# Two filler matmuls per expert pair, six shared-expert units moved into the pair loop, and a split last pass

## The edit

Two 512-column f16 matmuls, whose result nobody reads, go ahead of the transposes of each pair from the second on. Units 10 to 15 of the shared expert move from the front of the pair loop into it, one every fourth pair, use bank pO (the inner transposes then share pC), and keep their results in SBUF instead of adding them through `sums`. The store of the last sequence's rows is issued ahead of the loads of the second half of the weight ring. Pairs 28 to 31 all go by lane 0; lane 1 ends with pair 27, and its two regions are loaded and summed before the others. In the last pass GpSimd sums two regions in three chunks of four, VectorE in the fourth.

```diff
+UNITS_AHEAD = 10
+SERIAL = 4
+LANE1 = (PAIRS - SERIAL) // 2
+ADDS = 4
+def lane(p):
+    return p % 2 if p < PAIRS - SERIAL else 0
+def turn(p):
+    return p // 2 if p < PAIRS - SERIAL else LANE1 + p - (PAIRS - SERIAL)
+def pool_adds(c):
+    return c % ADDS != ADDS - 1
...
-        TAIL = ["g0 g1", "d0 g2 d1 g3 d2 g4 d3", "", "d4", "g5 g6 d5 g7 d6 d7", "", "g8 g9 d8 g10 d9 g11 d10", "",
-                "d11 g12 g13 d12 d13 g14 g15 d14 d15"]
+        TAIL = ["g0 g1", "d0 g2 d1 g3 d2 g4", "", "d3 d4", "g5 g6 d5 d6", "", "g7 g8 d7 g9 d8 d9"]
+        UP_AT = {1 + 4 * i: UNITS_AHEAD + i for i in range(SEQS - UNITS_AHEAD)}
+        DOWN_AT = {p + 2: j for p, j in UP_AT.items()}
...
             for r in range(in_w):
                 load_pair(r, r)
+            store_x1(SEQS)
+            store_rows(SEQS)
             sp.wait_ge(s_Sm, 2 * STEPS)
             for r in range(in_w, in_w + in_d):
                 load_pair(r, r)
...
-            store_x1(SEQS)
-            store_rows(SEQS)
...
+            sp.wait_ge(s_sc[1], 16 * LANE1)
             for c in range(FINALS):
-                sp.dma_start(fin[c], regions[c]).then_inc(s_fl[c], 16)
+                sp.dma_start(fin1[c], lanes[1][c]).then_inc(s_fb[c // 4], 16)
+            sp.wait_ge(s_sc[0], 16 * (PAIRS - LANE1))
+            for c in range(FINALS):
+                sp.dma_start(fin0[c], lanes[0][c]).then_inc(s_fl[c], 16)
...
+            def keep_busy(p):
+                for _ in range(2):
+                    nc.tensor.matmul(pT[p % 2][:, :], wshh[:, 0, 0:P], x1hl[:, 0, :, :].rearrange("p c n -> p (c n)"),
+                                     start=True, stop=True)
             def transpose_tokens(p):
                 r = p % XRING
+                wait(pe, s_xgT, p - 1)
+                if p >= 1:
+                    keep_busy(p)
                 pe.wait_ge(s_gath[r], 16 * (p // XRING + 1))
-                wait(pe, s_xgT, p - 1)
...
+                if p in UP_AT:
+                    unit_gate_up(UP_AT[p])
+                if p in DOWN_AT:
+                    unit_down(DOWN_AT[p])
...
+            def first_sums(i):
+                dve.wait_ge(s_fb[i], 64)
+                if i == 0:
+                    dve.wait_ge(s_uev, SEQS)
+                for c in range(4 * i, 4 * i + 4):
+                    nc.vector.tensor_tensor(fin1[c][:, 0, :, :], fin1[c][:, 0, :, :], fin1[c][:, 1, :, :], ALU.add).then_inc(s_fr, 1)
+                for c in range(max(4 * i, UNITS_AHEAD), 4 * i + 4):
+                    dve.wait_ge(s_fr, 4 * i + 4 + max(0, 4 * i - UNITS_AHEAD))
+                    nc.vector.tensor_tensor(fin1[c][:, 0, :, :], fin1[c][:, 0, :, :], late_sh[c - UNITS_AHEAD], ALU.add).then_inc(s_fr, 1)
...
                 if p >= 2:
                     weigh(p - 2)
+                if p in UP_AT:
+                    unit_product(UP_AT[p])
+                if p >= PAIRS - 1:
+                    first_sums(p - (PAIRS - 1))
+            first_sums(FINALS // 4 - 1)
...
                 if c < FINALS:
-                    dve.wait_ge(s_fl[c], 16)
-                    nc.vector.tensor_tensor(fin[c][:, 0, :, :], fin[c][:, 0, :, :], fin[c][:, 1, :, :], ALU.add).then_inc(s_fadd, 1)
+                    if pool_adds(c):
+                        dve.wait_ge(s_fp, sum(map(pool_adds, range(c + 1))))
+                    else:
+                        dve.wait_ge(s_fl[c], 16)
+                        nc.vector.tensor_tensor(fin0[c][:, 0, :, :], fin0[c][:, 0, :, :], fin0[c][:, 1, :, :], ALU.add).then_inc(s_fr, 1)
+                        dve.wait_ge(s_fr, FINALS + SEQS - UNITS_AHEAD + c // ADDS + 1)
+                    nc.vector.tensor_tensor(fin1[c][:, 0, :, :], fin1[c][:, 0, :, :], fin0[c][:, 0, :, :], ALU.add).then_inc(s_fadd, 1)
```

More of the change, by code:

```diff
@@ L242, in block_kernel @@
         ue = [xh[:, :].bitcast(F32), xl[:, :].bitcast(F32), gt[0][:, :], gt[1][:, :]]
[L244 to L249, removed]
+        late_sh = [y32[:, :], sq[:, :]] + [a[:, :, :].rearrange("p t n -> p (t n)") for a in (v32[0], v32[1], z, xn)]
+        late_sh = [a.rearrange("p (k n) -> p k n", k=FIN) for a in late_sh]
+        CHUNK = 2 * FIN * HID
+        fin0 = []
+        for area, words in ((D1, NQ * QH * T), (Wo32, NQ * OW), (flat, 2 * PREP)):
+            fin0 += [area[:, i * CHUNK:(i + 1) * CHUNK].rearrange("p (r k n) -> p r k n", r=2, k=FIN)
+                     for i in range(words // CHUNK)]
+        fin1 = [W32[:, i * CHUNK:(i + 1) * CHUNK].rearrange("p (r k n) -> p r k n", r=2, k=FIN) for i in range(FINALS)]
+        assert len(fin0) >= FINALS
         pA, pB, pC, pO = [ctx.enter_context(nc.psum_tensor(n, [P, 512], F32)) for n in ("pA", "pB", "pC", "pO")]
         pS = ctx.enter_context(nc.psum_tensor("pS", [P, QH, 512], F32))
-        pT, pH, pHT, pDn = [pA, pS[:, 0, :]], [pB, pS[:, 1, :]], [pC, pO], [pS[:, 2, :], pS[:, 3, :]]
+        pT, pH, pHT, pDn = [pA, pS[:, 0, :]], [pB, pS[:, 1, :]], [pC, pC], [pS[:, 2, :], pS[:, 3, :]]
         pGU, pUD = [pA, pS[:, 0, :]], [pS[:, 2, :], pS[:, 3, :]]
@@ L314, in block_kernel @@
         s_fp = sem("s_fp")
+        s_fb = [sem(f"s_fb{i}") for i in range(FINALS // 4)]
+        s_fr = sem("s_fr")
         s_fadd, s_fst, s_fag = sem("s_fadd"), sem("s_fst"), sem("s_fag")
@@ L319, in block_kernel @@
         HALF = [(0, 64), (64, 128)]
-        TAIL = ["g0 g1", "d0 g2 d1 g3 d2 g4 d3", "", "d4", "g5 g6 d5 g7 d6 d7", "", "g8 g9 d8 g10 d9 g11 d10", "",
-                "d11 g12 g13 d12 d13 g14 g15 d14 d15"]
-        BY_POOL = 12
+        TAIL = ["g0 g1", "d0 g2 d1 g3 d2 g4", "", "d3 d4", "g5 g6 d5 d6", "", "g7 g8 d7 g9 d8 d9"]
+        UP_AT = {1 + 4 * i: UNITS_AHEAD + i for i in range(SEQS - UNITS_AHEAD)}
+        DOWN_AT = {p + 2: j for p, j in UP_AT.items()}
         def has(g):
@@ L380, in _ @@
                              zeros[:, :].unsqueeze(1).broadcast_to([P, TOK // P, HID])).then_inc(s_zero, 16)
+            sp.dma_start(sums[UNITS_AHEAD * T:TOK, :].rearrange("(p r) m -> p r m", p=P),
+                         zeros[:, :].unsqueeze(1).broadcast_to([P, (TOK - UNITS_AHEAD * T) // P, HID])).then_inc(s_zero, 16)
             for i, done in enumerate((s_rows, s_x1r, s_x1s)):
@@ L439, in _ @@
                 load_pair(p, p % RING)
-            regions = sums[0:REGIONS * TOK, :].rearrange("(r c p k) n -> c p r k n", r=REGIONS, p=P, k=FIN)
-            for lane in range(2):
-                sp.wait_ge(s_sc[lane], 16 * (PAIRS // 2))
+            lanes = sums[0:REGIONS * TOK, :].rearrange("(s r c p k) n -> s c p r k n", s=2, r=2, p=P, k=FIN)
+            sp.wait_ge(s_sc[1], 16 * LANE1)
             for c in range(FINALS):
-                sp.dma_start(fin[c], regions[c]).then_inc(s_fl[c], 16)
+                sp.dma_start(fin1[c], lanes[1][c]).then_inc(s_fb[c // 4], 16)
+            sp.wait_ge(s_sc[0], 16 * (PAIRS - LANE1))
+            for c in range(FINALS):
+                sp.dma_start(fin0[c], lanes[0][c]).then_inc(s_fl[c], 16)
             sp.wait_ge(s_out, 16 * FINALS)
@@ L588, in unit_gate_up @@
                     pe.wait_ge(s_x1l, SEQS)
-                wait(pe, s_uact, j - 1)
+                if j < UNITS_AHEAD:
+                    wait(pe, s_uact, j - 1)
+                    bank = pGU[j % 2]
+                else:
+                    pe.wait_ge(s_uev, j)
+                    bank = pO
                 for s in range(2):
-                    last = group(pGU[j % 2][0:FF, s * T:(s + 1) * T],
+                    last = group(bank[0:FF, s * T:(s + 1) * T],
                                  [((wshh, wshl)[w][:, c, s * FF:(s + 1) * FF], units[j][:, t, c, :])
@@ L597, in unit_down @@
                 pe.wait_ge(s_ush, j + 1)
-                wait(pe, s_uev, j - 1)
+                if j < UNITS_AHEAD:
+                    wait(pe, s_uev, j - 1)
                 for t in range(NT):
-                    last = group(pUD[j % 2][:, t * HID:(t + 1) * HID], [(us[0:FF, j % 2, t * P:(t + 1) * P], wsd[:, :])])
+                    if j < UNITS_AHEAD:
+                        last = group(pUD[j % 2][:, t * HID:(t + 1) * HID], [(us[0:FF, j % 2, t * P:(t + 1) * P], wsd[:, :])])
+                    else:
+                        last = group(pO[:, t * HID:(t + 1) * HID], [(us[0:FF, j % 2, t:T:FIN], wsd[:, :])])
                 last.then_inc(s_udn, 1)
@@ L616, in step @@
                     piece(b, q, STEPS)
[L617 to L624, removed]
+                    for u in {2: "d3 d4", 3: "g5 g6 d5 d6", 5: "g7 g8 d7 g9 d8 d9"}.get(q, "").split():
+                        unit(u)
                     return
@@ L644, in step @@
                 if tail and q == 1:
-                    for u in "d1 g3 d2 g4 d3".split():
+                    for u in "d1 g3 d2 g4".split():
                         unit(u)
@@ L657, in _ @@
             last.then_inc(s_idp, 1)
-            for u in "d11 g12 g13 d12 d13 g14 g15 d14 d15".split():
-                unit(u)
+            def keep_busy(p):
+                for _ in range(2):
```

(69 more changed lines are left out.)

## What the kernel has to compute

```python
x = layernorm(x + attention(x, qkv_w, out_w, gate_w, norm_w))
# mixture of experts on all 4096 tokens
topk_w, topk_ids = grouped_topk(x @ gate_w, bias)          # 6 of 64
y = routed_moe(x, topk_w, topk_ids, w_gate, w_up, w_down)  # at most CAP = 48 tokens per expert
shared = silu(x @ ws_gate) * (x @ ws_up) @ ws_down
out = layernorm(x + y + shared)
```

## Baseline

| what | value |
|---|---|
| time, median of 3 (lowest to highest) | 1449.58 us (1448.25 to 1450.66) |
| profiled execution: its time / its span | 1447.97 us / 1446.1 us |
| TensorE busy over the span | 1355.4 us (94%) |
| granted TensorE clock, tenths by slices, last eight slices | 9 9 9 7 5 5 5 5 |
| first transposes of a pair / end of the last pair's down matmuls | 1266.0 us / 1372.3 us |
| last scatter starts on the DMA queues / lands | 1377.9 us / 1381.5 us |
| GpSimd issue of one gather, mean of 32 | 0.953 us |
| 12 f16 matmuls of 256 columns at full clock (gate and up of a unit) | 1.31 us |
| down matmuls of a unit at full clock | 1.13 us |
| last pass, per chunk, GpSimd: sum of two regions / power | 1.66 us / 0.70 us |
| last pass, per chunk, VectorE: two sums 0.67 and 0.69, statistics 2 x 0.41 and 2 x 0.16, two small ones 0.16 and 0.15 | 2.81 us |
| DMA between 1400 and 1430 us | 400 GB/s |

### Its profile

One profiled execution on the slowest core, in us unless ns is written; L12 is line 12 of the kernel. 1 busy time (PEld: TensorE's weight loads), 2 busy tenths in 40 slices (PEclk: granted clock), 3 DMA queues, 4 the chain that ended last, 5 costly groups with the idle time before them and its releaser, 6 DMA issues.

```text
span 1446.1 us, 36240 instructions
## 1 busy us (share of the span) xinstructions
PE 1355.4 (94%) x13832; PEld 1087.6 (75%) x13832; DVE 904.2 (63%) x2479; ACT 670.6 (46%) x1290; POOL 386.4 (27%) x434
## 2 busy tenths in 40 slices
PE   7999999999999999999999999999999999989900
PEld 5888888888888888888888888888888888734300
DVE  7857675666666666667675757665756665423355
ACT  7645454444454444444544444444544444422213
POOL 0222221212121212121212222212212122267655
PEclk9999999999999999999999999999999999975555
DMA  8820000000000000000000000000000005988487
GB/s 323 306 79 9 24 15 24 15 24 15 24 15 24 15 24 15 24 15 24 7 31 7 16 22 7 31 7 24 15 24 15 24 15 178 333 210 218 64 298 293
DMA packets 63554, 102.81 MB, mean 71 GB/s; under 512 B 5057, under 2 KB 38689, under 8 KB 62625
## 3 DMA queue, kind: packets, MB, share of 16 engines
q1 hardware_dynamic: 51232, 85.74, 17.3%
q0 software_dynamic: 5632, 8.26, 3.2%
q10 hardware_dynamic: 6656, 8.39, 1.6%
HBM read 68.16 MB, written 34.21 MB: 71 GB/s over the span
## 4 chain that ended last, share of the span: by engine, by line
PE 89%; DMA 3%; POOL 3%; DVE 2%; issue 1%; ACT 1%; SPq 0%; ACTq 0%; DVEq 0%; POOLq 0%
PE pA L455 24%; PE pB L455 23%; PE pC L531 13%; PE pO L545 12%; PE pS L517 10%; PE pS L692 2%; PE pS L679 1%; PE pC L455 1%; PE pB L679 1%; POOL sb_W L1260 1%; DMA sb_stage<-wprep 1%; PE pS L455 1%; DMA sb_stage<-gather_rows,sb_gidx 1%; DMA gather_rows<-sb_xr 1%; POOL sb_frs L1264 1%
## 5 line engine op out<-in xcount | busy, mean ns | idle before, releaser
L455 PE MATMUL pB<-sb_xh,sb_W 128*128 (+1 forms) x2048 | 350.4, 273 | 0.6 <-ACT sb_kh L753 0.5
L1193 POOL TENSOR_TENSOR sb_fold<-sb_sq 128x256 f32<-128x256 f32 x128 | 111.7, 873 | 894.1 <-ACT sb_sq L772 894.1
L455 PE MATMUL pB<-sb_xl,sb_W 128*128 (+1 forms) x1024 | 279.7, 273 | 0.0
L455 PEld LDWEIGHTS pB<-sb_xh,sb_W 128*128 128x128 f16 x2048 | 200.6, 98 | 24.8 <-DVE sb_W L883 0.8
L770 ACT ACTIVATE sb_yh<-sb_y 128x512 f16<-128x512 f32 x128 | 80.7, 630 | 286.3 <-DVE sb_y L899 286.3
L531 PE MATMUL pC<-sb_S,sb_v 128*64 128x256 f32 (+1 forms) x2048 | 194.7, 332 | 0.0
L907 DVE TENSOR_TENSOR sb_ql<-sb_q,sb_qh 128x512 f16<-128x512 f32 x128 | 88.0, 687 | 167.1 <-ACT sb_qh L746 163.8
L455 PE MATMUL pA<-sb_xh,sb_W 128*128 (+1 forms) x1024 | 175.9, 274 | 5.7 <-DVE sb_W L883 5.7
L745 ACT ACTIVATE sb_q<-pA 128x512 f32<-128x512 f32 x128 | 76.4, 597 | 222.7 <-PE pA L455 222.7
L455 PE MATMUL pA<-sb_W,sb_xh 128*128 128x256 f16 x1024 | 175.9, 274 | 2.2 <-ACT sb_qh L746 2.2
L545 PE MATMUL pO<-sb_Wo,sb_yh 128*128 128x256 f16 x1024 | 174.7, 273 | 1.0 <-DVE sb_yl L903 1.0
(11 more groups left out here) (204 smaller groups left out, 2336.6 us busy)
## 6 DMA issues: line engine op xcount, KB each, us to landing
sb_stage<-wprep SPq DMA_DIRECT2D x7, 1280.0 KB, 7.0
sums<-sb_zeros SPq DMA_DIRECT2D x2, 4096.0 KB, 24.3
sb_W<-sums SPq DMA_DIRECT2D x8, 1024.0 KB, 13.0
sb_W<-w_experts SPq DMA_DIRECT2D x16, 384.0 KB, 6.0
gather_rows<-sb_xr SPq DMA_DIRECT2D x16, 320.0 KB, 2.3
sb_D<-w_experts SPq DMA_DIRECT2D x12, 384.0 KB, 8.6
sb_xs<-xT SPq DMA_DIRECT2D x17, 256.0 KB, 2.9
sb_D<-decay SPq DMA_DIRECT2D x8, 512.0 KB, 8.1
```

The costliest lines, as they stand in the source:

```text
L455: last = nc.tensor.matmul(dst, a, m, start=(i == 0), stop=(i == len(terms) - 1), **kw)
L1193: nc.gpsimd.tensor_tensor(fold[:, :], sq[:, 0:T], sq[:, T:2 * T], ALU.add).then_inc(s_fold, 1)
```

## On the chip

The kernel needs nearly the same time, 0.44% less.

The kernel with the change took 1442.10 us (median of 6, 1440.58 to 1444.15) against 1449.01 us before: ratio 0.9956, interval 0.9946 to 0.9967. It is faster, by 7 us, where 36 us were forecast, and outside the range given. The profiled executions have spans of 1442.3 and 1446.1 us, only 3.8 us apart: the one after was the slowest of its six, so the traces account for 3.8 us and not for all 7.

The account below looks back on a forecast made before the run. TensorE was taken to pace the pair loop, with GpSimd and the DMA queues close behind, and VectorE the last pass. Gains of 10 + 14 + 16 - 4 = 36 us gave 1413 us, range 1392 to 1438 us in 8 cases of 10.

Parts of the forecast that it names:

- Pairs begin 10 us sooner: In front of the pair loop: the store issued earlier and six units fewer let the pairs begin about 10 us sooner.
- With fillers and units the clock comes back: In the pair loop: TensorE leaves half clock (0.50), where pairs are 3.40 us apart, against 1.93 us at full clock.
- the loop then goes at 2.8 us per pair: Pair loop: 1.93 us plus 0.44 for fillers and 0.45 for units; 32 pairs take about 90 us instead of 104.
- The last pass goes from 3.3 us to about 2.5 us per chunk: At the end: VectorE replaces GpSimd's sums as limit; 16 chunks give back 13 us, the shorter load 3 us more.
- The last four pairs lose 4 us: End of the pair loop: waiting for each other's scatters, with VectorE's first sums between weighings, loses some 4 us.
- The slower side: Pair loop: fillers fail to restore the clock, a pair costs 5.2 us, time near 1473 us; chance of slower 0.12.

## Afterwards

### Why the prediction was wrong, and where it was right

The main cause of the measured outcome: in the new order the kernel ends 75 to 78 us after lane 1's load is issued, in the changed kernel and in all six variants of it that were run, and that issue waits for the landing of lane 1's last pair, whose scatter started only 5.5 us sooner than in the kernel before (1362.1 against 1367.6 us). The fillers do not move that landing: with them alone taken out the kernel took 1442.8 us against 1442.1 us. The DMA queues set it in the first half of the loop and GpSimd's issue of scatters and gathers in the second: without the weight loads of the second half of the pairs the kernel took 1436.4 us, and with the gathers given to ScalarE 1433.3 us. So TensorE's full clock came to little: from pair 0 to pair 16 the loop took 54.2 us before the change and 54.8 us after it, from pair 16 to pair 27 37.4 us and 31.7 us.

The forecast was a sum of four terms, 10 + 14 + 16 - 4 = 36 us; the traces give 0.5 + 5.0 + 14.4 - 16.1 = 3.8 us (spans of the two profiled executions; the medians are 6.9 us apart).

- *Pairs begin 10 us sooner: wrong.* The forecast was about the whole wait of 10.09 us for the last rows to reach DRAM. With their store ahead of half of the weight loads that wait was 3.19 us, and the first gather was issued at 1256.3 us instead of 1262.8 us. But the weight loads that had been ahead of the store now ran beside the gathers, the second gather took 7.74 us from issue to landing, TensorE stood idle for 9.2 us and started the first pairs at half clock (0.50 from 1260 to 1270 us). The first scatter came 0.5 us sooner. With the weights of pairs 8 to 15 held back until the first six gathers had landed it came 6.6 us sooner still, yet the whole kernel took 1447.2 us: the queues took the lead back by pair 16. The head start was worth nothing as long as the queues held the first half of the loop.
- *With fillers and units the clock comes back: right; the loop then goes at 2.8 us per pair: wrong.* The clock was 0.98 to 1.00 in 1270 to 1310 us and 0.74 to 0.75 in 1310 to 1330 us. The fillers are only part of that: without them it still stood at 1.00 in 1270 to 1280 and 1330 to 1340 us. TensorE's own price was right: a pair with its fillers took about 2.3 us (transposes at 1289.48 and 1291.80 us), 2.73 us with its share of the units. The step that failed was to let TensorE set the pace, with GpSimd at 1.48 + 0.95 = 2.43 us below it: each of GpSimd's two issues has another 0.30 us in front, so a pair takes 3.04 us there, and 3.43 us on average in the first 16 pairs, where the queues also carry weights. The loop from the first scatter to pair 27's took 86.5 us instead of 91.5 us. I had named the queues as a floor under the pace, but not put a price on it. (In the table of the time before, the last pair's down matmuls end at 1372.3 us; TensorE's timeline has them end at 1374.6 us.)
- *The last pass goes from 3.3 us to about 2.5 us per chunk: right.* It ran at 2.47 us in the plain chunks, paced by VectorE, and from the last landing to the end the kernel needed 50.1 us instead of 64.5 us: 14.4 us against a forecast of 16 us.
- *The last four pairs lose 4 us: the worst-sized term, 16.1 us.* From pair 27's scatter to the last landing 30.1 us passed instead of 14.0 us. Yet the chain as such is not the loss: with both lanes used to the last pair, and VectorE's first sums behind all the weighings, the last scatter landed 18.6 us sooner and the kernel took 1449.3 us. The load of lane 1 (8 MB, 26 us) and VectorE's sums (6 us) run side by side with that chain and end last, at 1397.8 us. What I left out was that the work moved ahead of the last pass needs 32 us of its own after pair 27, where the kernel before had only 14.0 us of pairs left to run beside it.
- *The slower side, a loop at half clock some 60 us longer and a time near 1473 us, did not come*: the clock came back with the fillers, and without them the kernel took 1442.8 us all the same. Its sum was wrong too: it also took off the 14 us of a faster loop, which that case rules out; 1449.6 + 60 - 10 - 16 + 4 is about 1488 us.

On the share of GpSimd the Trainium skill, Perfetto Trace Analysis, section DMA Optimizations, says that where the making of descriptors is the limit, spreading the DMAs over the engines that can issue them may help. The trace agrees: with the gathers as plain transfers on ScalarE's queue pairs 16 to 27 took 24.6 us instead of 31.7 us.

### What to carry to other kernels

Before pricing a faster engine, write down the period of every other engine and queue in the loop, with the gaps between instructions in it; here 0.30 us twice turned 2.43 us into 3.04 us, and a doubled matmul clock bought 5 us in the loop where 14 us were forecast. Follow work that is moved ahead to the wait that starts it: a load that may begin only when a lane has landed is on the chain from that landing, and its own length counts unless as much other work is left to run beside it. And undo one part at a time: here the fillers measured zero, and the early end of one lane measured the whole 7 us.

### What the runs showed of the hardware

- A TensorE that the profile marks busy for 10.00 of 10 us still stood at 0.50 (1.2 GHz) when its work was the pairs alone, in the kernel before (1290 to 1370 us) and in the changed kernel without its fillers (1350 to 1360 us). With two full-width f16 matmuls in front of each pair the stretch from 1350 to 1360 us ran at 1.00, with TensorE busy 9.21 of 10 us. A busy engine alone did not bring the full clock back here. The fillers did not always keep it either: it was 0.74 from 1310 to 1320 us, behind a wait of 1.48 us for a gather.
- A small VectorE instruction took nearly as long as a GpSimd instruction beside it: one on 128x2 elements (L1226) took 0.12 us alone and 1.06 us (1407.72 to 1408.78 us) while GpSimd's sum ran from 1407.15 to 1408.77 us (over all 16 chunks its mean was 0.48 us); the sum at 1404.41 us took 1.63 us instead of 0.67 us beside another one of GpSimd's. The Trainium skill, SBUF — State Buffer, section SBUF: two separate sides, says that a VectorE instruction with two inputs in SBUF and a GpSimd instruction that reads SBUF need the same port pair, and that the one that starts first holds it to its end. The trace agrees: the two instructions above end at 1408.78 and 1408.77 us. So moving sums between the two engines did not give back all that their separate times promised.
